# First scores moved into the first stage's tail, parts stored in the layout of the stacks, running sums ahead of weight scaling

**Trace summary.** The page is one execution under the profiler, slowest core; times in us unless marked ns, Lnnn a source line. Parts: engine busy times, 40 slices in busy tenths (PEclk is TensorE's granted clock), DMA queues, the critical chain, the costliest instruction groups (busy, mean ns, idle before and its releaser), DMA issues.

```text
span 288.0 us, 4792 instructions
## 1 busy us (share of the span) xinstructions
PE 267.4 (93%) x1629; PEld 154.9 (54%) x1629; DVE 191.0 (66%) x639; ACT 148.7 (52%) x257; POOL 32.8 (11%) x31
## 2 busy tenths in 40 slices
PE   4988978959999999999999999999999999999996
PEld 4645744524554433344433443232576777778996
DVE  3157987763878999899889989792457465346111
ACT  2332463552557631765598499988735555343000
POOL 0963211241500520000000000000000000000000
PEclk9999997987999999999999999999999999999999
DMA  6950000057678621680000000000000000000111
GB/s 157 345 176 2 1 0 1 0 176 213 194 204 211 167 92 40 234 244 2 21 14 0 2 3 0 2 2 2 1 2 0 1 2 0 0 0 2 55 39 55
DMA packets 13008, 19.17 MB, mean 67 GB/s; under 512 B 1896, under 2 KB 10056, under 8 KB 12984
## 3 DMA queue, kind: packets, MB, share of 16 engines
q1 hardware_dynamic: 12984, 18.87, 22.0%
HBM read 14.37 MB, written 4.19 MB: 64 GB/s over the span
## 4 chain that ended last, share of the span: by engine, by line
PE 66%; DVE 12%; issue 7%; ACT 6%; SPq 4%; DMA 2%; POOL 1%; DVEq 0%; ACTq 0%; POOLq 0%
PE pair L831 12%; PE bank L734 10%; PE pv L775 10%; PE pair L749 9%; PE bank L877 8%; PE pair L674 3%; PE pv L674 2%; DMA region_e<-in_fwk_t 2%; PE pair L755 2%; DVE junk L1235 2%; PE pv L831 2%; ACT region_a L1015 2%; SPq L486 1%; PE pair L710 1%; POOL region_e L1082 1%
## 5 line engine op out<-in xcount | busy, mean ns | idle before, releaser
L1235 DVE CUSTOM_DVE_ANT_0 junk<-bank,cst 128x512 bf16<-128x512 f32 (+1 forms) x192 | 95.9, 554 | 11.3 <-PE bank L734 11.0
L1015 ACT ACTIVATE region_a<-pair 128x1024 f32<-128x1024 f32 (+3 forms) x96 | 73.6, 809 | 29.7 <-PE pair L755 21.0
L734 PE MATMUL bank<-k_stack,q_stack 96*128 96x512 bf16 (+1 forms) x192 | 51.8, 329 | 0.3 <-DVE mpart L1235 0.2
L749 PE MATMUL pair<-q_stack,k_stack 99*128 99x512 bf16 (+3 forms) x192 | 49.5, 327 | 1.4 <-ACT region_a L1015 1.3
L775 PE MATMUL pv<-region_a,vals 128*32 128x512 f32 (+3 forms) x384 | 40.8, 497 | 0.1
L734 PEld LDWEIGHTS bank<-k_stack,q_stack 96*128 96x128 bf16 x192 | 16.6, 97 | 38.1 <-DVE mpart L1235 26.1
L749 PEld LDWEIGHTS pair<-q_stack,k_stack 99*128 99x128 bf16 x192 | 17.4, 98 | 17.6 <-ACT region_a L1015 9.0
L755 PE MATMUL pair<-later_b,ident_b 128*128 128x128 bf16 x128 | 25.1, 219 | 0.0
L877 PE MATMUL bank<-w_down_hi,hidden 128*128 128x256 f32 x128 | 22.9, 281 | 0.0
L1058 ACT ACTIVATE vals<-pair 128x512 f32<-128x512 f32 x16 | 9.5, 596 | 21.6 <-PE pair L841 21.6
L877 PEld LDWEIGHTS bank<-w_down_hi,hidden 128*128 128x128 f32 x128 | 19.6, 188 | 0.0
(11 more groups left out here) (145 smaller groups left out, 409.4 us busy)
## 6 DMA issues: line engine op xcount, KB each, us to landing
spread<-region_c SPq DMA_DIRECT2D x8, 384.0 KB, 2.8
q_stack<-spread SPq DMA_DIRECT2D x8, 192.0 KB, 3.3
k_stack<-spread SPq DMA_DIRECT2D x8, 192.0 KB, 3.3
x_t<-in_xt SPq DMA_DIRECT2D x2, 512.0 KB, 8.1
region_b<-in_x SPq DMA_DIRECT2D x2, 512.0 KB, 9.4
q_stack<-spread SPq DMA_DIRECT2D x8, 128.0 KB, 3.1
k_stack<-spread SPq DMA_DIRECT2D x8, 128.0 KB, 3.3
region_c<-in_wdown_t SPq DMA_DIRECT2D x2, 512.0 KB, 4.3
```

Source lines behind the costliest of these rows:

```text
L734: nc.tensor.matmul(bank[use % RING][:, 0:keys], q_stack[0:KROWS, c, g, j, i % QT * P:(i % QT + 1) * P], k_stack[0:KROWS, g, k, j, 0:keys], ...
L749: last = nc.tensor.matmul(pair[m % 2][:, e, 0:BANK - q0], k_stack[0:KROWS + MROWS, g, b // QT, j, b % QT * P:(b % QT + 1) * P], q_stack[0: ...
L1015: nc.scalar.activation(probs[:, m % PRING, :, 0:columns], pair[m % 2][:, :, 0:columns], ACT.Exp, scale=HD ** -0.5).then_inc(exp_ready, 1)
L1235: nc.vector.tensor_tensor_reduce(junk[:, use % RING, 0:keys], bank[use % RING][:, 0:keys], cst[:, mask:mask + keys], 1.0, LOWEST, ALU.add, ...
```

**Timings so far.**

| | before |
|---|---|
| median of three runs | 289.99 us |
| profiled execution | 289.76 us, span 288.0 us, mean granted TensorE clock 0.981 |
| TensorE busy | 267.4 us (93%) |
| VectorE busy | 191.0 us (66%) |
| ScalarE busy | 148.7 us (52%) |
| GpSimd busy | 32.8 us (11%) |
| chain that ended last | TensorE 66%, VectorE 12%, issue 7%, ScalarE 6% |
| throwaway products | 19, 0.379 us each, from 84.8 to 113.1 us |

**Reference program.**

```python
x = x + spectral(layernorm(x))        # per head: fft of q and kv, each divided by its norm,
                                      # cumsum of kv over tokens, product, inverse fft, @ W_o.T
h = layernorm(x)
a = rmsnorm(h, ln1_w)
attn = causal_softmax(q(a) @ k(a).T / sqrt(16)) @ v(a) @ Wo.T
mod = 0.1 * tanh(attn @ A)
g = rmsnorm(h, ln2_w)
gate = silu(g @ W_in.T + mod * (g @ A) @ B)
x = x + h + (gate * (g @ W_up.T)) @ W_down.T
```

**Patch.** The scratch tensor `spread` gets the layout of the stacks: six slots in place of three parts. Each part is stored by itself as soon as it exists, into all the slots that want it, and a stack is loaded in one transfer in place of three. The second chunk's parts are stored ahead of the first row of maxima. In the first stage the scale of a tile (`norm_u`, `scale_u`) is taken one turn later; the running sum of the second tile reads the first tile itself, and GpSimd makes the sums ahead of or between the weight scalings. The first projections move between turns, the last tile is transposed into another bank, and three values tiles and the first three scores with their maxima stand in turn 10 and after it. The assumed durations that set the second stage's order are changed too.

```diff
+STACK_SLOTS = (((0, 3, 1), (3, 6, 2), (4, 5, 1)), ((2, 5, 1), (0, 6, 5), (1, 2, 1)))
-FIRST_STACKS = 2000
+FIRST_STACKS = 0
+EARLY_USES, EARLY_TILES = RING, 3
...
-    dve = 1500.0
+    dve = 1000.0
...
-PART_TURNS = {NT - 1: (0,), NT: (1, 2), NT + 1: (3,)}
+PART_TURNS = {NT - 1: (0, 1), NT: (2,), NT + 1: (3,)}
+CAST_LATE = {NT - 1: (0,), NT: (2,), NT + 1: (3,)}
+CAST_SOON = {NT: (1,)}
...
-STACK_LOADS = 2 * MROWS
+STACK_LOADS = 2
...
-        spread = nc.dram_tensor("spread", (2, 3, NC, NG, HD, G * BANK), BF16, kind="Internal").ap()
+        spread = nc.dram_tensor("spread", (2, NC, SLOTS, NG, HD, G * BANK), BF16, kind="Internal").ap()
...
+            def store_part(n, k):
+                hf, c, w = PROJECTIONS[n]
+                sp.wait_ge((part1, part2, part3)[k], n + 1)
+                first, end, step = STACK_SLOTS[w][k]
+                copies = len(range(first, end, step))
+                slots = spread[w, c, first:end:step, hf * NG // NI:(hf + 1) * NG // NI, :, :]
+                sp.dma_start(slots.rearrange("s g d (h n) -> (g d h) s n", h=G),
+                             part[w][hf][:, k, c * BANK:(c + 1) * BANK].unsqueeze(1).broadcast_to([P, copies, BANK]))\
+                    .then_inc(parts_out[c][hf], 16)
+            for n in range(0, 2 * NI, 2):
+                for k in range(MROWS):
+                    store_part(n, k)
+                    store_part(n + 1, k)
+                if n == 0:
+                    load_stacks(0)
             load_stacks(1)
...
+            for n, k in ((4, 0), (5, 0), (4, 1), (4, 2), (6, 0), (5, 1), (5, 2), (7, 0), (6, 1)):
+                store_part(n, k)
+            load_stacks(2)
+            for n, k in ((7, 1), (6, 2), (7, 2)):
+                store_part(n, k)
+            store_rows(0)
+            load_stacks(3)
+            store_rows(1)
+            load_stacks(4)
...
                 if t >= 1:
-                    pe.wait_ge(sum_ready, t)
-                    nc.tensor.matmul(PSUM_C[:, 0:D], ones, kv_sum[:, t, :], start=False, stop=True).then_inc(pe_cum, 1)
+                    if t >= 2:
+                        pe.wait_ge(sum_ready, t - 1)
+                    before = kv_sum[:, t, :] if t >= 2 else qkn[:, 0, D:2 * D]
+                    nc.tensor.matmul(PSUM_C[:, 0:D], ones, before, start=False, stop=True).then_inc(pe_cum, 1)
...
+                if n == NT + 2:
+                    values(0)
                 if 0 <= n - 4 < NT:
                     turn_u(n - 4)
+                if n == NT + 2:
+                    values(1)
+                    for use in range(EARLY_USES):
+                        use_ring(use)
+                    values(2)
...
+                if 0 <= n - 4 < NT:
+                    scale_u(n - 4)
+                for part_n in CAST_SOON.get(n, ()):
+                    first_part(part_n)
...
-                    scale_u(n - 3)
...
+            add_to_sum(1)
+            add_to_sum(2)
             pool.wait_ge(ld_ln, 16)
             pool.wait_ge(ld_attn, 32)
+            scale_attn(f_q, 0)
+            add_to_sum(3)
+            scale_attn(f_q, 1)
+            add_to_sum(4)
+            scale_attn(f_k, 0)
+            add_to_sum(5)
+            scale_attn(f_k, 1)
+            add_to_sum(6)
...
                 if 0 <= n - 1 < NT:
                     energy(n - 1)
+                if 0 <= n - 4 < NT:
+                    norm_u(n - 4)
                 if 0 <= n - 2 < NT:
                     multiply(n - 2)
                 if 0 <= n - 1 < NT:
                     unit(n - 1)
+                for part_n in SPLIT_TURNS.get(n, ()):
+                    rest_of(part_n)
                 if 0 <= n - 3 < NT:
                     norms(n - 3)
...
+            for use in range(EARLY_USES):
+                maxima(use)
```

More of the change, by code:

```diff
@@ L149, in attention_order @@
     pe = act = 0.0
-    dve = 1500.0
+    dve = 1000.0
     order = []
-    ring_free, landed, exp_done, weighed = {}, {}, {}, {}
+    ring_free = {use: use * 400.0 for use in range(EARLY_USES)}
+    landed, exp_done, weighed = {}, {}, {}
     split_done, pv_free = {}, 0.0
-    use = m = step = tile = 0
+    use, m, step, tile = EARLY_USES, 0, 0, EARLY_TILES
     project = 2 * NI
@@ L164, in attention_order @@
         elif tile < NT:
-            at_values = parts_done if tile == 1 else 0
+            at_values = parts_done if tile == EARLY_TILES else 0
         elif m < 2 * NSTEP:
@@ L178, in attention_order @@
                 pe = start + 220
-                dve = max(dve, pe + handoff) + 600
-                landed[USES[use][0]] = dve + dma
+                act = max(act, pe + handoff) + 580
+                landed[USES[use][0]] = act + dma
             else:
@@ L184, in attention_order @@
                 pe = start + keys * 0.42
-                dve = max(dve, pe + handoff) + 70 + keys * 1.04
+                dve = max(dve, pe + handoff) + 85 + keys * 1.04
                 if n == len(CHUNKS[UNITS[u][1]]) - 1:
-                    dve += 500
+                    dve += 900
                     split_done[u] = dve + handoff
-            ring_free[use] = dve + handoff
+            ring_free[use] = (act if USES[use][1] is None else dve) + handoff
             use += 1
@@ L192, in attention_order @@
             order.append((kind, project))
-            pe = start + 1720
+            pe = start + 1760
             act = max(act, pe + handoff) + 500
-            parts_done = dve = max(dve, act + handoff) + 950
+            parts_done = dve = max(dve, act + handoff) + 620
+            act += 500
             project += 1
@@ L198, in attention_order @@
             order.append((kind, tile))
-            pe = start + 910
-            act = max(act, pe + handoff) + 350
+            pe = start + 930
+            act = max(act, pe + handoff) + 450
             tile += 1
@@ L204, in attention_order @@
             _, _, q0 = STEPS[m // 2]
-            pe = start + 2 * (BANK - q0) * 0.42 + (110 if diagonal(m // 2) else 0)
+            pe = start + 2 * (10 + (BANK - q0) * 0.42) + (120 if diagonal(m // 2) else 0)
             buffer_free = weighed[(m - PRING) // 2] if m >= PRING else 0
-            act = max(act, pe + handoff, buffer_free) + 50 + 2 * (BANK - q0) * 0.84
+            act = max(act, pe + handoff, buffer_free) + 170 + 2 * (BANK - q0) * 0.84
             exp_done[m] = act + handoff
@@ L212, in attention_order @@
             _, _, q0 = STEPS[step]
-            pe = start + (BANK - q0) * 1.83
+            pe = start + 230 + (BANK - q0) * 1.66
             weighed[step] = pe
@@ L467, in seq_preln_kernel, with turned_u @@
         PSUM_QK, PSUM_C, PSUM_PT, PSUM_Y, PSUM_UT = (b8[0], b8[1], b8[2]), b8[3], b8[4], b8[5], b8[6]
+        def turned_u(t):
+            return b8[2] if t == NT - 1 else PSUM_UT
         @block.sync
@@ L475, in _ @@
             sp.dma_start(cst[:, 0:C_IDFT], consts[:, 0:C_IDFT]).then_inc(ld_dft, 16)
-            for n, (dst, src) in enumerate(((w_q, wq), (w_kv, wkv))):
-                sp.dma_start(dst[:, :, :], rows(src)).then_inc(ld_spec[n], 16)
+            for dst, src, landed in ((w_q, wq, ld_spec[0]), (w_kv, wkv, ld_spec[1])):
+                sp.dma_start(dst[:, :, :], rows(src)).then_inc(landed, 16)
             for c in range(NC):
@@ L494, in load_stacks @@
                 g, c = UNITS[unit]
-                sp.wait_ge(parts_out[c][g * NI // NG], 32)
+                sp.wait_ge(parts_out[c][g * NI // NG], 16 * 2 * MROWS)
                 for w, stack in enumerate((q_stack, k_stack)):
[L497 to L506, removed]
@@ L508, in store_parts @@
-            def store_parts(n):
-                hf, c, w = PROJECTIONS[n]
[L510 to L518, removed]
@@ L519, in _ @@
-            load_stacks(0)
-            load_stacks(1)
[L521 to L527, removed]
+                    place = stack[0:KROWS, c, g, :, :] if w == 0 else stack[0:KROWS, g, c, :, :]
+                    sp.dma_start(place.rearrange("p h n -> p (h n)"), spread[w, c, :, g].rearrange("s d n -> d s n"))\
+                        .then_inc(stacked[unit], 16)
@@ L528, in _, with store_rows @@
+            for n in range(0, 2 * NI, 2):
[4 more added lines that the diff above has]
+                    load_stacks(0)
+            load_stacks(1)
+            def store_rows(un):
                 g, c = UNITS[un]
@@ L531, in _ @@
                              mrows[:, un % 2, :]).then_inc(max_landed[un], 16)
-                for unit in ((3, 4), (5,), (6,), (7,), (), (), (), ())[un]:
+            for n, k in ((4, 0), (5, 0), (4, 1), (4, 2), (6, 0), (5, 1), (5, 2), (7, 0), (6, 1)):
[7 more added lines that the diff above has]
+            load_stacks(4)
+            for un in range(NU):
+                if un >= 2:
+                    store_rows(un)
+                for unit in ((), (5,), (6,), (7,), (), (), (), ())[un]:
                     load_stacks(unit)
@@ L540, in _ @@
                         for of_half in of_chunk:
-                            sp.wait_ge(of_half, 32)
```

(118 more changed lines are left out.)

**Forecast.** It took a chain of turns up to about 70 us, then steady VectorE and TensorE work, as the bound. Gains of 2.6 + 2.4 + 1.5 + 3 = 9.5 us, less 2, gave 7.5 us: 290 to 282.5 us, range 276 to 288.

**Effect.** The edit saved 2.8% of the run time.

The changed kernel takes 281.37 us (281.2 to 281.5 in four runs). The kernel before, measured again beside it, took 290.18 us (286.86 to 291.07). The ratio is 0.9716, with a 95% interval of 0.964 to 0.9793.

A forecast was written before the change was run, and what follows sets the result against it.

The forecast's parts named there:

- The second sum's wait for GpSimd, 2.6 us, vanishes: First stage: TensorE's second running sum no longer waits for GpSimd to scale weights first; 2.6 us gained.
- The square root's waits, 2.4 us, vanish: First stage: VectorE's stops for ScalarE's square root in six turns go, the scale coming one turn later; 2.4 us together.
- Work in the idle tail, 1.5 us: From 60 to 70 us: three values tiles and three scores fill part of TensorE's 2.59 us idle; perhaps 1.5 us.
- The clock, 3 us: Projection products at 63.22 and 69.91 us: a fuller TensorE stretch gets back about 3 us over the two groups there.
- 2 us off for a new wait at the early scores: First scores, now queued ahead of the last tile's turn, must have their stack; 2 us taken off the gain.
- The stores, with twice the bytes, stand against the change: Stores to the scratch tensor: six slots written instead of three, so twice the bytes, counted against the gain.
- The strongest way to the other side: TensorE stands at early scores for doubled stores and stack, its clock falls, later stacks come late: 292 us.

**Why the prediction was right, and where its terms were not.**

The main cause of the 8.8 us gained (290.18 to 281.37 us) is that everything the first pair of scores needs is ready sooner, the turns of the first stage, the stacks and the first row of maxima: the row leaves at 74.42 us instead of 83.49 us, and from the first pair of scores (at 78.15 us instead of 86.12 us) to the end everything is shifted by 8 to 8.5 us. The shorter first stage and the parts that are stored singly and early do this together. TensorE then stands idle less, and its clock does not fall, which is a part of the gain. The clock alone does not account for it: before, the chain that ended last ran through the turns and the projections at half clock, with the first stack close behind, so that a kernel with its clock kept up waited 2.30 us for that stack. The kernel before with throwaway products in two of its idle places took 286.2 us in the four executions at full clock, against a median of 289.67 us: about 3.5 us are the clock. With the old stores and loads put back, the changed kernel took 286.23 us (4.9 us more); with the old sums and scales put back, 286.72 us (5.35 us more, and 2.5 us in a single execution at full clock); without the early values and scores, 282.29 us (0.9 us more). These add up to 11.1 us, more than the gain: each of the edits lowers the clock somewhere again in some or all executions, so the clock is counted more than once. How the 4.8 us beyond the clock divide between stage and stores was not separated more finely. Three pieces of the change were never put back by themselves: the scale taken one turn later, the first projections moved between turns (the third parts of the first two are begun 7.6 us sooner, where the turns gave 2.6 us), and the assumed durations that set the second stage's order.

The forecast of 282.5 us, faster, was right in sign and size. Its terms, one by one:

- *The second sum's wait for GpSimd, 2.6 us, vanishes.* It did, but with the sums alone put back the kernel took 282.4 us, 1.0 us more. In the profiled executions the sum starts at 21.16 us instead of 22.41 us, and 0.44 us instead of 2.75 us behind the product of its own tile. That product came 1.1 us later in the changed kernel (20.72 against 19.66 us), and so did the first products on tokens (11.39 against 10.32 us), well ahead of the sums. So 2.3 us are gone from the wait, 1.0 us from the time, and what the late start took of the rest is not known. On the products themselves the wait was 2.16 us; 2.6 us is that of the weight load.
- *The square root's waits, 2.4 us, vanish.* They fell only to 1.8 us, but the turns got shorter: the reciprocal at 43.23 us came at 40.68 us, 2.55 us sooner, and 1.4 us of that was there from the first tile. So about 1.2 us, an estimate from these traces, as the scale alone was not put back.
- *Work in the idle tail, 1.5 us.* 0.9 us: without the early work TensorE idled 2.26 us and fell to half speed, but the first scores started no later (57.50 against 57.85 us).
- *The clock, 3 us.* About 3.5 us measured. The step was right, but the size partly by luck: the 3 us were read from the fall at 62 us alone, and with the clock kept up there the first scores still waited for the k stack (they ran at 69.35 us instead of 69.58 us). The fall at 45 us, 3.4 us at half speed on the chain of turns, was not counted.
- *2 us off for a new wait at the early scores.* That wait is 1.40 us, and another of 1.48 us, which was not foreseen, came at the row of maxima: 2.9 us in all.
- *The stores, with twice the bytes, stand against the change.* This is the step that failed. The forecast noted that singly stored parts start sooner, but took them as a relief of a cost. With the old stores and loads put back the kernel took 4.9 us more, about as much as with the old first stage: the first scores came 2.2 us later (60.03 against 57.85 us), the row of maxima stood 1.8 us in the queue, and the clock fell for 3.2 us behind the wait for it. The strongest way to the other side, TensorE standing at the early scores with its clock falling again, for which the forecast gave 292 us, is much what happened when the parts were stored only when whole: 292.3 us, with waits of 4.83 us at the first scores and 5.72 us at the row.

So terms that were too large (the sum's wait by 1.6 us, the square root's by 1.2 us, the tail's by 0.6 us) were made up by one that was left out. That the total came within 1.1 us of 281.37 us is in part luck.

On the clock, the traces show falls to 1.2 GHz at or just behind waits of TensorE of 1.44, 2.02, 2.26, 2.30, 2.45, 2.50, 4.83 and 5.72 us, and none at nine others over 1 us between 14 and 90 us, of 1.40 to 1.74, 2.16 and 3.17 us; at 45 us, and at 47 us with the old first stage, it fell behind several waits under 1 us each. So in these traces the length of one wait does not tell whether the clock falls. The Trainium skill, in "TensorE: Matmul & The Clock Gate", section "Part 1: The HAM clock gate (the "warmup" mystery)", says that activity releases a throttle that holds by default, and that the number of slow products of the same kernel varies from run to run. The runs agree that it varies: the kernel before had mean clocks of 0.976 to 0.994, with 290.8 to 291.4 us at 0.976, 288.1 to 290.3 us at 0.982 and 285.4 to 288.3 us at 0.993 to 0.994, while the changed kernel, at 0.999 to 1.0, kept within 281.2 to 281.5 us.

On the stores, the Trainium skill advises in "DMA: Bandwidth & Descriptors", section "Rules for kernel authors", to coalesce many small transfers into one. The issue of the loads agrees: three transfers for a stack half took 1.8 to 2.8 us to issue, one takes 0.6 to 0.7 us. For the stores the measurement goes the other way: 24 in place of 8, twice the bytes, and faster, because each leaves when its part exists; the same 24 issued late took 292.3 us.

**What to carry to other kernels.**

A transfer that others wait for should leave when its piece exists, in the layout that its reader wants, and a small row on the critical path must not stand in the queue behind large stores: the same stores held back until whole cost 10.9 us. Before counting a wait or a slow stretch that is removed at its full length, look for what stands close behind it: with the clock kept up in the kernel before, TensorE waited 2.30 us for the stack instead. A TensorE that idles less can keep its clock, and here the time varied less with it: by 0.3 us in four executions, where the kernel before varied by 6 us.

**What the runs showed of the hardware.**

- Issuing matters as well as moving: with the old loads one stack half kept the queue for 1.8 us in three issues, with one transfer 0.6 us.
- A row of 12 KB, which the next scores wait for, was there at latest 2.6 us after its issue before (83.49 to 86.12 us), and landed 3.6 us after it in the changed kernel (74.42 to 78.01 us), where the DMA engines were 95% busy from 70 to 80 us.
- Filling two idle places of the kernel before with throwaway products ended the falls of the clock in those places, but not in others: in the profiled execution it fell at 22.4 us, ahead of the filled places, at a wait of 2.02 us, and at 70.4 us behind one of 2.30 us.
- A full clock alone does not make the time steady: four executions with a mean clock of 1.0, of that same kernel, took 285.89 to 287.54 us.
